# First attention: another order of the uses of TensorE's two-bank ring, with context and x transposed in a quad's last tile

**Profile.** How to read it: one execution, slowest core, us unless ns; L and a number is a source line. 1 busy time by engine, 2 the same in 40 slices (tenths; PEclk the granted TensorE clock), 3 DMA queues, 4 the chain that set the end, 5 groups by cost and what they waited for, 6 DMA issues and landing times. The chain is left out here.

```text
span 1606.7 us, 28105 instructions
## 1 busy us (share of the span) xinstructions
PE 1188.2 (74%) x8831; PEld 775.2 (48%) x8831; DVE 1112.5 (69%) x5293; ACT 817.6 (51%) x1675; POOL 447.9 (28%) x625
## 2 busy tenths in 40 slices
PE   1878999999996476647486777777777747499974
PEld 0445656565655322212184545545545437366652
DVE  2477665665668566997954999999999960266635
ACT  1444555555553136866552555555554523377751
POOL 0122232232222100000004334344444320157761
PEclk9989999999998698879897566666676757699997
DMA  7000000000000710000000000000000214011110
GB/s 197 20 11 15 14 25 13 20 18 13 25 13 2 86 19 0 0 0 0 0 0 11 8 14 18 14 16 15 16 16 11 50 45 83 23 39 46 41 34 10
DMA packets 69977, 40.09 MB, mean 25 GB/s; under 512 B 38666, under 2 KB 62676, under 8 KB 69844
## 3 DMA queue, kind: packets, MB, share of 16 engines
q1 hardware_dynamic: 68276, 35.32, 9.9%
q10 hardware_dynamic: 1568, 3.18, 0.6%
HBM read 26.73 MB, written 11.76 MB: 24 GB/s over the span
## 5 line engine op out<-in xcount | busy, mean ns | idle before, releaser
L857 DVE TENSOR_TENSOR at_sd<-at_s,at_mk 128x512 f32<-128x512 f32 x64 | 44.2, 690 | 158.5 <-PE at_s L701 158.2
L1696 DVE MATCH_REPLACE8 at_rest<-at_m,at_rest 128x64 f32<-128x64 f32 x768 | 151.0, 217 | 0.0
L806 POOL TENSOR_TENSOR at_pr<-at_sd,at_sm 128x512 f32<-128x512 f32 x64 | 67.1, 1048 | 183.5 <-DVE at_sm L868 183.5
L1408 PE MATMUL at_ring<-at_ht,g_m 128*96 128x512 f32 x128 | 108.4, 999 | 10.9 <-ACT at_ht L1480 10.9
L1694 DVE MAX8 at_m<-at_rest 128x8 f32<-128x64 f32 x768 | 106.8, 217 | 0.9
L1457 PE MATMUL at_f<-g_film,at_ut 97*128 97x256 f32 x128 | 64.4, 657 | 46.9 <-ACT at_ut L1519 46.9
L1422 PEld LDWEIGHTS at_s<-at_ctxt,at_qm 98*128 98x128 f32 x512 | 78.4, 236 | 34.2 <-issue 27.5
L1588 POOL TENSOR_TENSOR at_df<-at_so,at_rest 128x512 f32<-128x512 f32 x32 | 40.5, 1267 | 184.4 <-ACT at_rest L1501 184.4
L701 PEld LDWEIGHTS at_s<-at_kt,at_qt 64*64 64x64 f32 x2048 | 65.5, 136 | 47.1 <-ACT at_vq L683 12.9
L774 ACT COPY at_pts<-at_pt 128x512 f32<-128x512 f32 x64 | 37.5, 587 | 99.2 <-PE at_pt L709 99.2
L1422 PE MATMUL at_s<-at_ctxt,at_qm 98*128 98x64 f32 x512 | 77.9, 318 | 13.1 <-ACT at_ctxt L1482 11.5
(11 more groups left out here) (309 smaller groups left out, 3176.2 us busy)
## 6 DMA issues: line engine op xcount, KB each, us to landing
at_ctxn<-in_ctx SPq DMA_DIRECT2D x32, 192.0 KB, 2.6
at_mk<-mask_rows SPq DMA_DIRECT2D x16, 256.0 KB, 3.5
skewed_taps<-g_taps_sb SPq DMA_DIRECT2D x1, 4096.0 KB, 33.4
mix_tb<-skewed_taps SPq DMA_DIRECT2D x16, 256.0 KB, 4.8
out<-g_x SPq DMA_DIRECT2D x16, 256.0 KB, 2.5
u_t<-at_ut ACTq DMA_DIRECT2D x16, 194.0 KB
mx_ut<-u_t SPq DMA_DIRECT2D x16, 194.0 KB
g_x<-in_x SPq DMA_DIRECT2D x2, 512.0 KB, 5.8
```

The source lines that it names most:

```text
L806: pool.tensor_tensor(pr[:, t % 2, :, :], sd[:, n % DEEP, :, :], sm[:, n % DEEP, :].unsqueeze(2).to_broadcast([P, 8, SEQ]), ALU.mult).then_ ...
L1408: last = pe.matmul(slot[0:C, :], g.m1[:, k - 1, :], ht[:, x.u, :], start=True, stop=True)
L1696: last = dve.match_replace(rest[:, x.par, k, :], m8[:, x.par, k, r, :], src[:, x.par, k, :], -3.0e38)
```

**Timings so far.**

| | before |
|---|---|
| median of three runs (lowest to highest) | 1612.42 us (1609.6 to 1614.67) |
| profiled execution, its own time | 1608.52 us |
| span in its trace | 1606.7 us |
| TensorE matmul busy (PE), share of the span | 1188.2 us, 74% |
| VectorE (DVE) | 1112.5 us, 69% |
| ScalarE (ACT) | 817.6 us, 51% |
| GpSimd (POOL) | 447.9 us, 28% |
| mean granted TensorE clock | 0.828 |
| first and last transposes of context (L653) | start at 40.6 and 472.0 us |

**Reference program.**

```python
x = x + _L0_xattn_ref(_layernorm(x), ctx_768, mask, W_q, W_k, W_v, W_o, b_o)
...
def _L0_xattn_ref(x, context, mask, W_q, W_k, W_v, W_o, b_o):   # 8 heads of 64
    q = (x @ W_q).reshape(b, n, HEADS, DIM_HEAD)
    k = (context @ W_k).reshape(b, j, HEADS, DIM_HEAD)
    v = (context @ W_v).reshape(b, j, HEADS, DIM_HEAD)
    sim = jnp.einsum('bihd,bjhd->bhij', q, k) * scale
    sim = jnp.where(mask[:, None, None, :], sim, max_neg)
    attn = jax.nn.softmax(sim, axis=-1)
    out = jnp.einsum('bhij,bjhd->bihd', attn, v).reshape(b, n, INNER)
    return out @ W_o + b_o
```

**Patch.** The 15 uses are spread over the tiles as 4, 4, 3 and 4. Keys of quad q+1 come in tile 0 of quad q, queries in tile 1, three of the values in tile 2, and the last of the values, next of quad q-1, and context and x of quad q+2 in tile 3. Context and x of quads 0 and 1 are transposed before the first tile. The uses are numbered in the order in which they come, and the number picks the bank and the value waited for.

```diff
-        CTX, NORM, NEXT = ("context", 0), ("norm", 0), ("next", 0)
-        K, Q, V = ([(name, i) for i in range(4)] for name in ("keys", "queries", "values"))
-        order = (CTX, NORM, K[0], K[1], K[2], K[3], Q[0], Q[1], Q[2], Q[3], V[0], NEXT, V[1], V[2], V[3])
-        spread = (order[0:5], order[5:10], order[10:13], order[13:15])
-        USES = len(order)
...
+        def front_of(q, t):
+
+            if t < 2:
+                return [("keys" if t == 0 else "queries", i, q + 1) for i in range(4)]
+            if t == 2:
+                return [("values", i, q + 1) for i in range(3)]
+            return [("values", 3, q + 1), ("next", 0, q - 1), ("context", 0, q + 2), ("norm", 0, q + 2)]
+
+        def before_all():
+
+            return [("context", 0, 0), ("norm", 0, 0), *front_of(-1, 0), *front_of(-1, 1), *front_of(-1, 2),
+                    ("values", 3, 0), ("context", 0, 1), ("norm", 0, 1)]
+
+        number = {}
+        for use in before_all() + [use for q in range(QUADS) for t in range(QT) for use in front_of(q, t)] + [
+                ("next", 0, QUADS - 1)]:
+            if 0 <= use[2] < QUADS:
+                number[use] = len(number)
+
+        def through(name, k, q):
+
+            return number[name, k, q] + 1
...
+        def front_pe(pe, uses):
+            for use in uses:
+                if use not in number:
                     continue
+                name, k, q = use
+                u, n = q % 2, number[use]
...
+                if name == "context":
+                    pe.wait_ge(ctx_in[u], 32 * (q // 2 + 1))
+                if name == "norm":
                     pe.wait_ge(xn_ready, q + 1)
+                if name == "next":
+                    pe.wait_ge(next_ready, q + 1)
                 wait(pe, ring_evac, n - 1)
+                if name == "keys" and k == 0:
+                    pe.wait_ge(ring_evac, through("context", 0, q))
+                if name == "queries" and k == 0:
+                    pe.wait_ge(ring_evac, through("norm", 0, q))
...
-                pe.wait_ge(ring_evac, start(q + 1))
+                pe.wait_ge(ring_evac, through("values", 3, q))
...
-                        front_pe(pe, j + (u == 1), 1 - u, t)
+                    front_pe(pe, front_of(q, t))
...
-            front_pe(pe, 0, 0)
+            front_pe(pe, before_all())
...
-            for q in (QUADS - 2, QUADS - 1):
-                turn_next(pe, q, turned_next(q) - 1, ring[q % 2])
+            front_pe(pe, [("next", 0, QUADS - 1)])
...
-                    dve.wait_ge(ring_ready, turned_next(q - 1))
+                    dve.wait_ge(ring_ready, through("next", 0, q - 1))
...
-                dve.wait_ge(ring_evac, turned_next(q))
+                dve.wait_ge(ring_evac, through("next", 0, q))
```

More of the change, by code:

```diff
@@ L619, in _ @@
             sp.dma_start(g.taps_out, s4.taps[:, :].unsqueeze(1).to_broadcast([D, SEQ, 2 * SEQ])).then_inc(g.taps_stored, 16)
[L621 to L640, removed]
-                    continue
-                if kind == CTX:
-                    pe.wait_ge(ctx_in[u], 32 * (j + 1))
-                if kind == NORM:
+        def front_pe(pe, uses):
+            for use in uses:
+                if use not in number:
+                    continue
+                name, k, q = use
+                u, n = q % 2, number[use]
+                slot = ring[n % 2]
+                if name == "context":
+                    pe.wait_ge(ctx_in[u], 32 * (q // 2 + 1))
+                if name == "norm":
@@ L658, in front_pe @@
+                if name == "queries" and k == 0:
+                    pe.wait_ge(ring_evac, through("norm", 0, q))
+                if name == "keys":
                     last = pe.matmul(slot[:, :], s4.wk[:, k * P:k * P + P], ctxt[:, u, :], start=True, stop=True)
-                elif name == "queries":
+                if name == "queries":
                     last = pe.matmul(slot[:, :], s4.wq[:, k * P:k * P + P], xnt[:, u, :], start=True, stop=True)
-                else:
-                    last = pe.matmul(slot[:, :], ctxt[:, u, k * P:k * P + P], s4.wv[:, :], start=True, stop=True)
@@ L663, in front_pe @@
[L663 to L683, removed]
+                if name == "values":
+                    last = pe.matmul(slot[:, :], ctxt[:, u, k * P:k * P + P], s4.wv[:, :], start=True, stop=True)
@@ new lines, in front_pe @@
+                for t in range(QT):
+                    if name == "context":
+                        last = pe.transpose(slot[0:C, t * P:t * P + P], ctxn[:, u, t, :], g.ident[:, :])
+                    if name == "norm":
+                        last = pe.transpose(slot[:, t * P:t * P + P], xn[:, u, t, :], g.ident[:, :])
+                    if name == "next":
+                        last = pe.transpose(slot[:, t * P:t * P + P], nx[:, t, :], g.ident[:, :])
+                last.then_inc(ring_ready, 1)
@@ new lines, in front_act @@
+        def front_act(act, uses):
+            for use in uses:
+                if use not in number:
+                    continue
+                name, k, q = use
+                u, n = q % 2, number[use]
+                slot = ring[n % 2]
+                act.wait_ge(ring_ready, n + 1)
+                if name == "context":
+                    ins = act.copy(ctxt[:, u, :], slot[0:C, :])
+                elif name == "norm":
+                    ins = act.copy(xnt[:, u, :], slot[:, :])
+                elif name == "next":
+                    ins = act.copy(f.piece(q), slot[:, :])
+                else:
+                    to = {"keys": kt, "queries": qt, "values": vq}[name]
+                    ins = act.copy(to[:, u, k, :], slot[:, :])
@@ L692, in scores @@
                 u = q % 2
-                pe.wait_ge(ring_evac, through(q, Q[3]))
+                pe.wait_ge(ring_evac, through("queries", 3, q))
                 wait(pe, s_taken, n - 1)
@@ L738, in body @@
                     n, q = 8 * j + 4 * u + t, 2 * j + u
-                    more = not (isinstance(q, int) and q == QUADS - 1)
-                    if more:
-                        front_pe(pe, j + (u == 1), 1 - u, t)
+                    front_pe(pe, front_of(q, t))
                     scores(n + AHEAD)
@@ L769, in body @@
                     n, q = 8 * j + 4 * u + t, 2 * j + u
-                    more = not (isinstance(q, int) and q == QUADS - 1)
-                    if more:
-                        front_act(act, j + (u == 1), 1 - u, t)
+                    front_act(act, front_of(q, t))
                     act.wait_ge(pt_ready, n + 1)
@@ L781, in body @@
                                  cp[b][:, 0:PAIRS0 * SEQ].rearrange("p (h s) -> p h s", s=SEQ)).then_inc(c_evac, 1)
-            front_act(act, 0, 0)
+            front_act(act, before_all())
             for n in range(AHEAD):
@@ L786, in _ @@
             each_quad(act, body)
-            for q in (QUADS - 2, QUADS - 1):
-                keep_next(act, q, turned_next(q) - 1, ring[q % 2])
+            front_act(act, [("next", 0, QUADS - 1)])
         @block.gpsimd
@@ L839, in norm @@
                 q = 2 * j + u
-                if not early(q):
-                    dve.wait_ge(ring_ready, through(q - 2, NORM))
+                if q >= 2:
+                    dve.wait_ge(ring_ready, through("norm", 0, q - 2))
                 dve.wait_ge(rstd_ready, q + 1)
@@ L887, in next_norm @@
                 q = 2 * j + u
-                if not (isinstance(q, int) and q == 0):
-                    dve.wait_ge(ring_ready, turned_next(q - 1))
+                if q > 0:
+                    dve.wait_ge(ring_ready, through("next", 0, q - 1))
                 dve.wait_ge(next_rstd, q + 1)
```

**After the run.** New time over old: 0.9843, so faster.

| | before | after |
|---|---|---|
| median (lowest to highest) | 1612.14 us (1609.6 to 1614.67, 4 runs) | 1586.24 us (1584.99 to 1589.01, 4 runs) |
| ratio to before, 95% interval | | 0.9843 [0.9827, 0.986] |
| profiled execution, its own time | 1608.52 us | 1584.99 us |
| its span | 1606.7 us | 1583.2 us |
| the layer after starts its first matmul at | 554.2 us | 531.0 us |

A forecast was written before the change was run, and what follows sets the result against it. The prediction took TensorE to bound the first attention. Removing 1.98 us of waits a quad, less 0.35 and 0.3 coming in, nets 1.3, or 16 us over twelve quads: 1612.4 - 16 = 1596 us, range 1588 to 1606.

The forecast's parts named there:

- TensorE's idle time in the steady quads counts in full: First attention's steady stretch: matmuls busy 25.89 of a quad's 28 us, so about 2.1 us of idle time a quad counts.
- 1.98 us of waiting a quad would vanish: Ring: next's 1.28 us wait for normed x in tile 2 and keys' 0.70 for copied context in tile 0 vanish.
- two smaller waits would come in: Tile 2: some 0.35 us waiting for GpSimd's probabilities; tile 3: an estimated 0.3 us among three short transposes on two banks.
- The net of 1.3 us a quad: Steady quads: waits removed less waits added give 1.3 us a quad, 16 us over twelve quads.
- the opening comes out even: Before the first scores: two transposes put ahead cost about 1 us, which shorter first tiles give back.
- The range ended at 1588 us: Whole kernel: forecast range of 1588 to 1606 us around a likeliest time of 1596 us.
- The way it was to come out not faster: Tile 3's four uses chain with ScalarE's copies, GpSimd's wait grows, quads stay 28 us: 1614 us; within 0.3% 0.11, slower 0.03.

**Why the time fell, and why by more than predicted.**

**The main cause.** TensorE sets the pace of the first attention, and it takes its work in the order of the program, so a use of the ring that waits for another engine holds up all behind it. The old order read two operands right after they were asked for: the transposes of next waited 1.28 us in every quad for VectorE's normed x, and the first keys 0.70 us for ScalarE's copy of the context. The new order reads both about a tile later, and both waits are gone: in the twelve steady quads 15.4 and 8.4 us fell to nothing, waits of 3.9 and 3.2 us came in, and a quad went from 28.05 to 26.55 us. That is 17.9 of the 23.2 us gained in the traces. Put back one at a time, context costs 0.50 us a quad and next 0.95, which is nearly all of the 1.49. The even spread of the uses over the tiles isn't the cause: with next put back into an equally even spread a quad took 27.50 us, and with context put back, in the old uneven spread, 27.06.

**Point by point.**

- That TensorE's idle time in the steady quads counts in full: right. Busy time stayed (25.89 us in 28 before, 25.96 in 26.55 after), idle time fell from 2.1 to 0.6 us, and the quad shortened by that difference.
- That 1.98 us of waiting a quad would vanish: right to the hundredth.
- That two smaller waits would come in, 0.35 us for GpSimd's probabilities in a quad's third tile and 0.3 us among the transposes of its last tile: right in place and kind, measured 0.26 and 0.33. (The first sum, from 266.9 to 267.21 us, gives 0.3 and not 0.35.)
- The net of 1.3 us a quad: a little low, measured 1.49. Besides the 0.09 us of the first new wait, it left out 0.12 us that the old order lost in a quad's last tile before the transposes of the probabilities (the scores ended at 273.01 us, the transposes started at 273.13); with four uses in that tile it is gone. Over twelve quads 17.9 us, not 16.
- That the opening comes out even, the transposes ahead of the first scores costing about 1 us that shorter first tiles give back: this step failed. The first tile came 1.58 us later, but the ninth 5.3 us sooner. The prediction read the waits of the steady quads and took none from the opening, though a figure that it quotes held one: the 11.6 us that the keys idled from 100 to 440 us are ten waits of 0.70 and one of 4.61. There ScalarE runs three table functions in the fourth tile, its copy of quad 2's context stood behind them, and the three keys behind that wait met the low granted clock (0.50), so that six matmuls took 5.23 us and not 2.90. In the changed kernel that context is copied before the functions: the wait is 1.03 us, two keys are left behind it, at the high level (1.00), and the step into the fifth tile takes 10.69 us instead of 14.04. With that one context put back it took 14.16 us again; with the functions moved out of that tile the old order's step took 7.44.
- The range ended at 1588 us because the opening was zero in it: 17.9 and 5.3 make 23.2 us. The medians are 25.9 us apart, as the profiled executions, 23.5 us apart, lay 3.6 and 1.3 us under theirs.
- The way it was to come out not faster, a chain of the last tile's four uses with ScalarE's copies, didn't happen: the four cost 0.33 us of waiting, and the wait for GpSimd stayed at 0.26.

**What stays open.** The opening's 5.3 us are only in part shown to be due to the functions. With the functions moved a tile later in both orders, the gap between the medians fell from 24.6 to 19.9 us and at the ninth tile it turned around, so it hangs on where they stand. But much of it is the clock that TensorE met behind its waits: about 2.3 of the 3.35 us in the step into the fifth tile, and in the step into the ninth, worth 1.70 us, TensorE was busy throughout, at a granted clock of 0.80 before and 1.00 after. That the waits brought the low clock about is likely and not shown. With the context put back in every quad the opening lost 10.7 us, but 4.6 of them were there by the second tile, up to which that kernel's order is the one of the kernel before, whose second tile started 5.7 us sooner. The 0.95 us between the fifth and the eighth tile stay unexplained.

**What to carry to other kernels.**

On an engine that works in order and sets the pace, look for each wait that ends on a result another engine was asked for only just before, and put independent work of the same engine between; such waits can be read off the list of waits, and here they added up. Then count the new waits at the new places, which here gave back 0.6 of 2.1 us. Do that sum for the opening from its own rows too: an operation that runs once on a side engine can hold a copy that the steady stretch never sees held.

**What the hardware showed beside that.**

**The clock of the opening.** The granted clock is one of two levels, 1.2 and 2.4 GHz, so a mean between 0.5 and 1 is a mixture. The same matmuls took different times from trace to trace: the first eight of the keys 4.73 us before, 5.02 and 4.86 us in the two traces of the changed kernel and 6.74 us with the context put back. The profile shows a granted clock of 1.00 from 40 to 56 us in all four, so it doesn't tell why. From 66 to 76 us it shows a difference, in the view of busy times for the kernel before, the changed kernel and the kernel with the context put back:

```profile
66.00:76.00 10.00, 9.28 (x114) 5.52 (x114) 6.96 (x23) 5.30 (x11) 1.04 (x1) 1.00 0.01 2
```

```profile
66.00:76.00 10.00, 8.94 (x112) 5.72 (x112) 6.27 (x22) 4.67 (x9) 1.04 (x1) 0.86 0.01 2
```

```profile
66.00:76.00 10.00, 9.32 (x75) 5.09 (x75) 4.97 (x20) 3.62 (x7) 0.00 (x0) 0.50 0.00 1
```

The last sat at the low level throughout and got through 75 matmuls, after TensorE had waited 3.57 us, up to 63.0 us, for a context copy. The kernel before takes the same matmuls in the same order up to there and waited as long, up to 61.0 us; it fell to the low level too, but was back at 1.00 from 65 us. The Trainium skill (TensorE: Matmul & The Clock Gate, Part 1) says that the throttled level is the default, that activity releases it, and that the same kernel shows different numbers of slow matmuls from run to run; these two traces, with the same matmuls at 0.50 and at 1.00, agree.

**ScalarE's order.** In the old order the matrix for the context copy was ready by 96 us and the copy began at 100.27, behind the functions. The Trainium skill (TensorE: Matmul & The Clock Gate, Architectural detail) calls ScalarE's queue strictly first in, first out; the 4.61 us wait agrees.
